# Graph network, ranks of edges by source: the keys of a group reach VectorE by a transfer in place of a product of TensorE

## The edit

`fetch` is now called for each group. It brings the group's 512 keys as 32-bit integers from `src_t`, a second copy of the input in column order, to all 128 partitions, into one of four buffers in SBUF. VectorE's comparisons read that buffer instead of `row_ps`. The product, its constant, its semaphore and its PSUM bank are gone, and so are the transfers of two rows for each chunk. The transfers of `widen`, which bring the keys for the lookup, stay. `fetch` for a group waits until the comparisons of the group four before it are done.

```diff
--- before.py
+++ after.py
@@ -973,8 +973,7 @@
                 self.hot_lo = [sb(st, f"hot_lo{k}", [EP, CH, 128], BF16) for k in range(2)]
                 self.hot_hi = [sb(st, f"hot_hi{k}", [EP, CH, NB], BF16) for k in range(2)]
                 self.keys = [sb(st, f"keys{k}", [EP, CH]) for k in range(2)]
-                self.key_rows = [sb(st, f"key_rows{k}", [2, CH * EP], BF16) for k in range(2)]
-                self.parts = sb(st, "parts", [2, 1, EP], BF16)
+                self.key_wide = [sb(st, f"key_wide{n}", [EP, GR * EP], I32) for n in range(4)]
                 self.wide = [sb(st, f"wide{n}", [NP, 2, GR * EP], BF16)[:, :, :] for n in range(3)] if wide is None else wide
                 self.minus_p = sb(st, "minus_p", [NP, 1])
                 self.minus_big = sb(st, "minus_big", [NP, 1])
@@ -992,14 +991,13 @@
                 bank = ps(st, "count_bank", [NP, 512])
                 self.count_ps = bank[:, 0:GROUPS * NB].rearrange("p (q h) -> p q h", q=GROUPS)
                 self.back_ps = bank[:, 512 - GR * BATCH:].rearrange("p (g m) -> p g m", g=GR)
-                self.row_ps = ps(st, "row_ps", [EP, GR * EP])
-                self.look_ps = ps(st, "look_ps", [NB, GR * EP])
+                self.look_ps = [ps(st, f"look_ps{n}", [NB, GR * EP]) for n in range(1)]
                 self.pos_ps = ps(st, "pos_ps", [BATCH, GR * EP])
-                (self.ready, self.hots, self.widened, self.lifted, self.shown, self.placed, self.rowed, self.sames, self.looked,
+                (self.ready, self.hots, self.widened, self.lifted, self.shown, self.placed, self.sames, self.looked,
                  self.picked, self.counted, self.ranked, self.pos_out, self.pos_back, self.pos_kept) = (K.sem(n) for n in (
-                     "rank_ready", "rank_hots", "keys_widened", "keys_lifted", "keys_shown", "counts_placed", "keys_rowed", "sames",
+                     "rank_ready", "rank_hots", "keys_widened", "keys_lifted", "keys_shown", "counts_placed", "sames",
                      "looked", "picked", "rank_counted", "ranked", "pos_out", "pos_back", "pos_kept"))
-                self.keys_in = [K.sem(f"keys_in{k}") for k in range(2)]
+                self.keys_in = [K.sem(f"keys_in{n}") for n in range(4)]
                 self.wide_in = [K.sem(f"wide_in{n}") for n in range(3)]
 
             def chunk(self, r):
@@ -1010,17 +1008,6 @@
 
                 b, _, last = self.at[r * GROUPS + GROUPS - 1]
                 return b if last else None
-
-            def fetch(self, eng, who, r):
-
-                K.wait(eng, who, self.rowed, GROUPS * (r - 1))
-                at = self.chunk(r) * CH * EP
-                eng.dma_start(self.key_rows[r % 2][:, :], lh_rows[:, at:at + CH * EP]).then_inc(self.keys_in[r % 2], 16)
-
-            def key_row(self, n):
-
-                r, q = divmod(n, GROUPS)
-                return self.key_rows[r % 2][:, q * GR * EP:(q + 1) * GR * EP]
 
             def widen(self, eng, who, n):
 
@@ -1029,13 +1016,12 @@
                 at = (self.chunk(r) * CH + q * GR) * EP
                 eng.dma_start(self.wide[n % 3], lh_rows[:, at:at + GR * EP].unsqueeze(0).to_broadcast([NP, 2, GR * EP])).then_inc(self.wide_in[n % 3], 16)
 
-            def row(self, pe, n):
-
+            def fetch(self, eng, who, n):
+
+                K.wait(eng, who, self.sames, n - 3)
                 r, q = divmod(n, GROUPS)
-                if q == 0:
-                    pe.wait_ge(self.keys_in[r % 2], 16 * (r // 2) + 16)
-                K.wait(pe, "pe", self.sames, n)
-                nc.tensor.matmul(self.row_ps[:, :], self.parts[:, 0, :], self.key_row(n), start=True, stop=True).then_inc(self.rowed, 1)
+                at = (self.chunk(r) * CH + q * GR) * EP
+                eng.dma_start(self.key_wide[n % 4][:, :], on_all(A["src_t"][at:at + GR * EP], EP)).then_inc(self.keys_in[n % 4], 16)
 
             def count(self, pe, r):
 
@@ -1068,15 +1054,13 @@
 
                 pe.wait_ge(self.ready, 1)
                 self.count(pe, 0)
-                self.row(pe, 0)
 
             def group_pe(self, pe, n):
 
                 r, q = divmod(n, GROUPS)
-                more = n + 1 < self.groups
                 K.wait(pe, "pe", self.shown, n + 1, self.placed, (n + GROUPS - 1) // GROUPS, self.picked, n)
-                nc.tensor.matmul(self.look_ps[:, :], self.place[n % (2 * GROUPS)][:, :], self.hot_lo_t[n % 2][:, :], start=True, stop=False)
-                nc.tensor.matmul(self.look_ps[:, :], self.big[:, :], self.hot_hi_t[n % 2][:, :], start=False, stop=True).then_inc(self.looked, 1)
+                nc.tensor.matmul(self.look_ps[0][:, :], self.place[n % (2 * GROUPS)][:, :], self.hot_lo_t[n % 2][:, :], start=True, stop=False)
+                nc.tensor.matmul(self.look_ps[0][:, :], self.big[:, :], self.hot_hi_t[n % 2][:, :], start=False, stop=True).then_inc(self.looked, 1)
                 if n:
                     self.add_up(pe, n - 1)
                 if q == 2:
@@ -1084,8 +1068,6 @@
                         self.turn_back(pe, self.ended(r - 1), r + 1)
                     if r + 1 < self.chunks:
                         self.count(pe, r + 1)
-                if more:
-                    self.row(pe, n + 1)
 
             def end_pe(self, pe):
 
@@ -1105,7 +1087,7 @@
             def pick(self, act, n):
 
                 K.wait(act, "act", self.looked, n + 1, self.ranked, n - 1)
-                nc.scalar.activation(self.part[n % 2][:, :], self.look_ps[:, :], ACT.Relu, bias=self.minus_big[0:NB, 0:1]).then_inc(self.picked, 1)
+                nc.scalar.activation(self.part[n % 2][:, :], self.look_ps[0][:, :], ACT.Relu, bias=self.minus_big[0:NB, 0:1]).then_inc(self.picked, 1)
 
             def take_pos(self, act, b, end):
 
@@ -1134,8 +1116,6 @@
 
             def start(self, c):
 
-                pair = node_of[0:2, 0:1].to_broadcast([2, EP])
-                c.link(nc.vector.tensor_scalar(self.parts[:, 0, :], pair, 127.0, 1.0, ALU.mult, ALU.add))
                 c.link(nc.vector.tensor_scalar(self.minus_p[:, :], node_of[:, 0:1], -1.0, None, ALU.mult))
                 c.link(nc.vector.memset(self.minus_big[:, :], -MOST))
                 c.link(nc.vector.tensor_scalar(self.big[:, :], ident[0:NB, 0:NB], MOST, None, ALU.mult))
@@ -1185,16 +1165,17 @@
                         dve.wait_ge(self.placed, r)
                     self.place_on(dve, c, r)
                     dve.wait_ge(self.hots, r + 1)
-                K.wait(dve, "dve", self.rowed, n + 1, self.ranked, n - 1)
+                K.wait(dve, "dve", self.keys_in[n % 4], 16 * (n // 4) + 16, self.ranked, n - 1)
+                rows = self.key_wide[n % 4]
 
                 def same_before(g):
                     at = slice(g * EP, (g + 1) * EP)
-                    return nc.vector.scalar_tensor_tensor(same[:, at], self.row_ps[:, at], key[:, q * GR + g:q * GR + g + 1], before[0:EP, 0:EP],
+                    return nc.vector.scalar_tensor_tensor(same[:, at], rows[:, at], key[:, q * GR + g:q * GR + g + 1], before[0:EP, 0:EP],
                                                           ALU.is_equal, ALU.mult)
 
                 def same_later(g):
                     ahead = same[:, (g + 1) * EP:]
-                    return nc.vector.scalar_tensor_tensor(ahead, self.row_ps[:, (g + 1) * EP:], key[:, q * GR + g:q * GR + g + 1], ahead,
+                    return nc.vector.scalar_tensor_tensor(ahead, rows[:, (g + 1) * EP:], key[:, q * GR + g:q * GR + g + 1], ahead,
                                                           ALU.is_equal, ALU.add)
 
                 for g in range(1, GR):
@@ -1386,8 +1367,8 @@
                 for part, keys in enumerate((lo_d, hi_d)):
                     act.dma_start(edge_rows(lh_rows[part, :]), keys[:, :]).then_inc(keys_stored, 16)
                 act.wait_ge(keys_stored, 32)
-                R.fetch(act, "act", 0)
                 for n in range(3):
+                    R.fetch(act, "act", n)
                     R.widen(act, "act", n)
                 R.begin_act(act)
                 for r in range(AHEAD):
@@ -1395,8 +1376,7 @@
                         R.group_act(act, r * GROUPS + q)
                         if r * GROUPS + q + 3 < R.groups:
                             R.widen(act, "act", r * GROUPS + q + 3)
-                        if q == 0 and r + 1 < AHEAD:
-                            R.fetch(act, "act", r + 1)
+                            R.fetch(act, "act", r * GROUPS + q + 3)
                 R.end_act(act)
                 act.wait_ge(base_kept, 1)
                 act.wait_ge(R.pos_kept, len(R.targets))
@@ -1813,8 +1793,8 @@
                                  zeros[:, :].unsqueeze(1).to_broadcast([EP, FILL // zeros.shape[1], zeros.shape[1]])).then_inc(cleared, 16)
                     sp.wait_ge(cleared, 16 * (n + 1))
                 for r in range(RANKED):
-                    R.fetch(sp, "sp", r)
                     for q in range(GROUPS):
+                        R.fetch(sp, "sp", r * GROUPS + q)
```

## The computation

```python
edge_index = jnp.stack([src, dst])            # 200000 edges, sorted by dst; 12500 nodes of 32 features
h = jnp.maximum(_layernorm(x, axis=-1), 0.0)
x = x + _L0_gnn_ref(h, edge_attr3_2x32, src, dst, ...)   # attention: gathers by src and dst, softmax over each dst, segment sums
h = jnp.maximum(_layernorm(x, axis=-1), 0.0)
x = x + _L1_gnn_ref(h, edge_index, 12500)                # segment_sum(h[src], dst)
h = jnp.maximum(_layernorm(x, axis=-1), 0.0)
x = x + _L2_gnn_ref(h, edge_index, edge_attr_4, edge_attr_8, ...)   # messages by a small network of the edge, summed by dst
h = jnp.maximum(_layernorm(x, axis=-1), 0.0)

def _L3_gnn_ref(h, edge_index, w, fc_w, fc_b, bias):
    ...
    hp = jnp.einsum('nf,hfo->hno', h, w)
    ...
    e = a_src[:, src] + a_dst[:, dst] + fc_b[0]
    e = jax.nn.leaky_relu(e, negative_slope=0.2)
    seg_max = jax.ops.segment_max(e.T, src, num_segments=n)   # by src, the order that the edges are not in
    ...
    agg = jax.vmap(lambda m: jax.ops.segment_sum(m, src, num_segments=n))(msg)
    out = agg.mean(axis=0) + bias
    return out
x = x + _L3_gnn_ref(h, edge_index, L3_gnn_w, ...)
```

## Where the time went without the edit

| | before |
|---|---|
| median of 3 runs | 9887.65 us (9881.41 to 9893.21) |
| profiled execution | 9868.95 us, span 9866.9 us |
| VectorE busy | 7740.6 us (78%) |
| GpSimd busy | 7204.9 us (73%) |
| TensorE busy (weight loads) | 4777.8 us (48%) (1694.6 us, 17%) |
| ScalarE busy | 4079.1 us (41%) |
| DMA | 917.52 MB, mean 93 GB/s |

### Its profile

The page is one execution under the profiler, slowest core; times in us unless marked ns, Lnnn a source line. Parts: engine busy times, 40 slices in busy tenths (PEclk is TensorE's granted clock), DMA queues, the critical chain, the costliest instruction groups (busy, mean ns, idle before and its releaser), DMA issues. The chain is left out here.

```text
span 9866.9 us, 63496 instructions
## 1 busy us (share of the span) xinstructions
PE 4777.8 (48%) x14448; PEld 1694.6 (17%) x14499; DVE 7740.6 (78%) x11138; ACT 4079.1 (41%) x5781; POOL 7204.9 (73%) x7431
## 2 busy tenths in 40 slices
PE   3347000007825777777288888989534444200002
PEld 2322000002212222222022222222211222000002
DVE  8997999668868888888388888888646767588872
ACT  0006444225504777777222222222124454477750
POOL 5777777767777777777677777777677777777767
PEclk6558555558956887887587777777667777655555
DMA  7324677544442333333111111111110111244432
GB/s 262 91 52 120 245 248 252 184 136 164 152 146 52 82 81 79 81 80 79 40 36 29 29 27 28 29 26 28 25 16 22 60 44 44 59 142 138 144 112 55
DMA packets 560372, 917.52 MB, mean 93 GB/s; under 512 B 233401, under 2 KB 418922, under 8 KB 509694
## 3 DMA queue, kind: packets, MB, share of 16 engines
q10 hardware_dynamic: 97032, 462.15, 12.3%
q1 hardware_dynamic: 228662, 294.79, 9.8%
q0 software_dynamic: 234304, 156.53, 9.6%
HBM read 505.87 MB, written 406.95 MB: 93 GB/s over the span
## 5 line engine op out<-in xcount | busy, mean ns | idle before, releaser
L1743 POOL DMA_INDIRECT hs<-tab_h,src_i x3136 | 2986.4, 952 | 1069.4 <-issue 960.8
L1337 POOL DMA_INDIRECT en<-tab_s,src_i x1568 | 1489.2, 950 | 557.8 <-issue 477.0
L2038 PE MATMUL tp_ps<-w_pair,x 128*128 128x512 f32 x1568 | 1134.5, 814 | 200.1 <-DVE prod_b L2176 199.4
L2461 POOL DMA_INDIRECT rows_src<-out_rows,pos x784 | 757.4, 966 | 239.1 <-issue 239.1
L2473 POOL DMA_INDIRECT hs<-tab_h,ptr x784 | 741.0, 945 | 238.9 <-issue 238.9
L839 PE MATMUL turn<-ident,tot 128*2 128x128 f32 x2 | 0.7, 372 | 1258.8 <-DVEq L875 1258.8
L1197 DVE SCALAR_TENSOR_TENSOR same<-row_ps,keys,same 128x384 bf16<-128x384 f32 (+2 forms) x1176 | 565.9, 481 | 28.1
L1192 DVE SCALAR_TENSOR_TENSOR same<-row_ps,keys,before 128x128 bf16<-128x128 f32 x1568 | 440.4, 344 | 183.1 <-PE row_ps L1038 165.6
L2173 DVE TENSOR_TENSOR prod_a<-tp_ps,zz 128x768 f32<-128x768 f32 x392 | 374.8, 956 | 261.8 <-PE tp_ps L2039 245.9
L806 DVE TENSOR_TENSOR_SCAN sheld<-skeep,sheld 128x1088 f32<-128x1088 f32 (+1 forms) x196 | 377.9, 1928 | 243.7 <-ACT sheld L798 243.4
L1078 PE MATMUL look_ps<-hot_lo_t,place 128*98 128x512 f32 x784 | 538.1, 775 | 0.0
(11 more groups left out here) (436 smaller groups left out, 13960.3 us busy)
## 6 DMA issues: line engine op xcount, KB each, us to landing
sums<-rows ACTq DMA_DIRECT2D x98, 1088.0 KB, 4.2
wide<-lh_rows SPq DMA_DIRECT2D x336, 256.0 KB
sums<-rows ACTq DMA_DIRECT2D x147, 512.0 KB, 2.7
ev_rows<-zeros ACTq DMA_DIRECT2D x16, 3136.0 KB
raw<-ev_rows ACTq DMA_DIRECT2D x49, 1024.0 KB, 4.9
r<-in_edge_attr_2x ACTq DMA_DIRECT2D x49, 1024.0 KB
y_rows<-r ACTq DMA_DIRECT2D x49, 1024.0 KB, 4.2
y<-y_rows SPq DMA_DIRECT2D x49, 1024.0 KB, 5.0
```

What stands on the lines that cost most here:

```text
L1337: pool.indirect_dma_start(en[s][:, g, :], None, tab_s0, bass.IndirectOffsetOnAxis(ap=src_i[:, p * 2 * CH + g:p * 2 * CH + g + 1], axis=0)) ...
L1743: pool.indirect_dma_start(rows[k][:, g, :], None, tab_h, bass.IndirectOffsetOnAxis(ap=src_i[:, t * CH + g:t * CH + g + 1], axis=0)).then_i ...
L2038: nc.tensor.matmul(o, x2[k][:, a, b * EP:(b + 1) * EP], w3_cols, start=True, stop=False)
L2461: pool.indirect_dma_start(rows_src, bass.IndirectOffsetOnAxis(ap=pos2[s][:, g:g + 1], axis=0), out_rows[s][:, g, :], None).then_inc(sent_r ...
```

## Measured

Change in run time: +0.31%.

The kernel after the change takes 9916.16 us (median of 17 runs, 9891.33 to 9926.20), the kernel before 9886.62 us (median of 17, 9850.67 to 9895.37). The ratio is 1.0031, with a 95% interval of 1.0023 to 1.0039: slower by about 30 us. The prediction was 9887 us, the same, with a range up to 9903 us.

The account below looks back on a forecast made before the run. GpSimd's gathers were taken to pace both rank stages, so the 165.6 us removed and the added transfers both lay beside that chain. The terms summed to 0 on the path: 9887 us, range 9870 to 9903.

Parts of the forecast that it names:

- What bounds the stage: Both stages that make ranks: GpSimd's gathers, one every 1.245 us, set the pace, not TensorE or VectorE.
- the wait of 196.5 us for gathered rows: Cited as showing a rank stage ending with other engines waiting for gathered rows: 196.5 us in a stretch of 900 us.
- What leaves the path: Both rank stages: 392 TensorE products and VectorE's 165.6 us wait for them go, all beside GpSimd's chain.
- What is added: Rank stages: 392 transfers of 256 KB, about 52 GB/s beside 82, with DMA engines busy under a half.
- The length of the comparisons: VectorE's comparisons, 2.57 us a group, now read SBUF and were expected to keep much the same length.
- The slower case that was spelled out: VectorE's comparisons half as long again from SBUF: about 140 us more, near 10030 us; slower overall had chance 0.08.
- The sum on the path is 0, with a few us either way: Both rank stages: VectorE finishes ranks earlier, then waits longer for the same gathers; net 0, few us at stage ends.
- The one sentence that looked for damage to the gathers: GpSimd's gathers: no row shows them coming sooner; extra traffic could delay them a little instead, with no size given.

Follow-up runs that it names:

- a kernel with 134 GB/s there: The kernel before plus the change's transfers for the second stage's 336 groups, into two buffers nobody reads: 9885.87 us, ratio 0.9992.

## Afterwards

### Why the prediction was wrong

The main cause: VectorE's comparisons of the keys had one input in PSUM and have both in SBUF after the change, and a gather of GpSimd that starts while such a comparison runs is held until the comparison ends. In the second stage with ranks the mean gather grew from 944 to 966 ns, and 1401 gathers times 22 ns are 31 us of a measured loss of 30 us. With the added transfers alone the kernel took 9885.87 us beside 9886.67 before; with the comparisons of the second stage moved to SBUF and no added transfer 9935.20 us; with the whole change but the keys copied on to PSUM for VectorE 9883.96 us.

- What bounds the stage: right. It was said that GpSimd's gathers, one each 1.245 us, pace both stages with ranks. They still do, and for just that reason 22 ns on each of them shows in full in the time. One reading was loose: the wait of 196.5 us for gathered rows, cited for the end of the second stage, is from its middle (3500 to 4400 us).
- What leaves the path: right. The product and VectorE's wait for it, 165.6 us, were said to be worth nothing. In the first stage VectorE came to layer 0's edges earlier (its first comparison of `zw` with `fifth` started at 937.7 us instead of 990.0) and ended them no earlier (the last one started at 2183.8 us against 2182.0); from 1900 to 2200 us ScalarE waited for the stored gathered rows for 146.6 us, against 146.3.
- What is added: right for the transfers. The added traffic was said to fit. It brings the second stage from 81 to 129 GB/s, and a kernel with 134 GB/s there kept 944 ns a gather.
- The length of the comparisons: right. They were expected to stay much the same, and take 347 and 484 ns, against 344 and 481. The slower case that was spelled out, comparisons half as long again and about 10030 us, did not come.
- The step that failed: "The sum on the path is 0, with a few us either way". It had no term for what VectorE's reads from SBUF do to the gathers; they were priced only as VectorE's own time. Their price fell on the engine on the path: the gather's length was in effect taken as fixed, and it went from 944 to 966 ns, 31 us in place of 0. The one sentence that looked for damage to the gathers named the traffic, which cost nothing.

The hint was in the trace of before. In the stage behind (4830 to 6990 us), where VectorE has instructions with two inputs in SBUF, the same gathers took a mean of 961 ns, and in the second stage with ranks 944. All 92 of them that started 100 ns or more after such an instruction of 384 columns began, with it still running 141 ns later, were over 955 ns; none of the 305 that had VectorE's product `prod_a`, with one input in PSUM, running 130 ns after their start was. The groups of the page give 952 ns for both stages together, and the prediction read that row without splitting it by stage.

The Trainium skill, page SBUF — State Buffer, section Who interferes with whom, says that a VectorE instruction with two SBUF inputs contends with a GpSimd instruction that reads SBUF, since its second input comes through a read interface that the two engines share, and that one with at most one SBUF input, outside VectorE's two-port modes, does not. The traces agree on both sides: of the gathers of the second stage that started 100 ns or more behind a comparison, all 215 were held with both inputs in SBUF and none of 319 with one in PSUM. The same page, section SBUF: two separate sides, says that whichever of the two starts first has the shared ports for its whole instruction and the other is blocked. The traces agree for a gather that comes second: it takes longer by what the comparison had left at the gather's start less 130 ns. They differ for a comparison that comes second: the 268 comparisons of 384 columns that began inside a gather took a mean of 611 ns and at most 618, so a gather did not block them. That it is the gather's reading of its offsets that is held is an explanation that fits the page; the traces show when the gather is held, not what it reads.

### What to carry to other kernels

When an operand of VectorE moves from PSUM to SBUF, count the inputs that then lie in SBUF, and look at what GpSimd does at the time; if indirect gathers are on the path, keep one input in PSUM, with a copy by an idle ScalarE if need be. An engine's own time says nothing of what it does to its neighbour, so split the mean length of the instruction on the path by stage before taking it as a constant. And work taken off an engine that waits anyway is worth nothing, while 2% more on the engine that paces the stage comes through whole.

### What the runs showed of the hardware that was not expected

- Who is first decides. In the second stage after the change, all 215 gathers that started 100 ns or more behind a comparison with both inputs in SBUF, with enough of it left, were held; of the 142 in which a comparison began while none ran at their start, none was. Of the 246 held gathers 244 had a comparison running at their start.
- A held gather is released at the end of the comparison: in 244 of 246 cases its excess over 944 ns is, within 25 ns, the comparison's end less the moment 130 ns after the gather's start. The mean excess of a held gather is 130 ns, the longest 448 ns.
- A comparison that began less than about 100 ns ahead of the gather holds it only at times: of the gathers after the change with such a comparison still running 141 ns after their start, 28 of 102 were held where it began 40 to 99 ns ahead of them, and 1 of 131 where it began less than 40 ns ahead. So the same reads can cost more or less by the moments at which they meet the gathers.
- VectorE hardly pays: its 384-column comparison took 611 ns instead of 609, and the longest of its 256-column ones 553 ns instead of 486.
- In the first stage the 56 groups ended within 240 gathers with an excess of 1.2 us in all, and the second stage started 0.5 us later. The loss is that of the second stage.
